# Order of the first round of a set-mixed convolution: logits of the first tiles, the first tile's seed, selection and x tails

## The edit

`SOON` falls from 6 to 4 tiles. The first image pair's logits are made in two parts: of the first 4 tiles behind the first two tiles' head products, with a semaphore of their own, and of the other 14 behind tile 3's first points. The first tile is made like all others, in half-width pairs with a seed, so `op_neg`, its semaphore and its column of the constants go. On VectorE the coupler's tails come ahead of the weights' tails, the selection's chain is mixed with the weights' tails and the seeds, two x tails (the second halves of points 1 and 0) move behind the first tile's halving, and the late selection's steps move forward by one tile or part of one. ScalarE has its large weight head ahead of the two rest heads, and the exponential between the copies of m1. The input of the first half of the first round (`load_res(0, 0)`) is loaded ahead of `rest_fill(0)`, and GpSimd's second bias block stands behind tile 2 in place of tile 0.

```diff
 PIX = 2 * TILES
-SOON = 6
+SOON = 4
 SOON_PIX = 2 * SOON
...
 BIAS_AT = (0, 0, 1, 2, 3, 4)
-BIAS_FIRST_AT = (0, 0, 4, 5, 10, 13)
+BIAS_FIRST_AT = (0, 2, 4, 5, 10, 13)
 TAIL_PARTS = 2
...
 EVEN_TILES = 2
-SEEDED = 1
-NEG_COLS = (K - 1) * PW + SEEDED * P
 POINTS_AT = (5, 6, 7, 8)
...
 logit_done = sem("logit_done")
+logit_soon = sem("logit_soon")
 exp_done = sem("exp_done")
...
         cols = slice(PW + FIRST_PAIRS, PADDED)
-        for part, (done, src) in enumerate(((h_done, v_head), (t_done, v_tail))):
+        for part, (done, src) in enumerate(((h_done, v_head), ((t_rest, t_done)[g], v_tail))):
             wait(done, 2 * g + 2)
...
         first_fill(k, 1)
-    rest_fill(0)
     load_res(0, 0)
+    rest_fill(0)
     rest_fill(1)
...
-    def logits(m):
+    def logits(m, soon=False):
-        pe.wait_ge(h_done, m * NP + 2)
-        pe.wait_ge(t_done, m * NP + 2)
+        if soon:
+            pe.wait_ge(h_zero, 2)
+            pe.wait_ge(t_first, 2)
+            pe.wait_ge(c_tails, 1)
+        else:
+            pe.wait_ge(h_done, m * NP + 2)
+            if isinstance(m, int) and m == 0:
+                pe.wait_ge(t_rest, 2)
+            else:
+                pe.wait_ge(t_done, m * NP + 2)
+        first = isinstance(m, int) and m == 0
         lg = logit_ps.rearrange("p (b t a s) -> p t a b s", b=2, t=TPI, a=2)
-        for t in range(TPI):
+        for t in range(SOON) if soon else range(SOON if first else 0, TPI):
             at = slice(PW + t * P, PW + (t + 1) * P)
...
                                         start=n == 0, stop=n == len(parts) - 1)
-        last.then_inc(logit_done, 1)
+        last.then_inc(logit_soon if soon else logit_done, 1)
...
-    def whole(x, t, dst, fresh, term, rows=range(K)):
...
         def piece(i, term, rows):
-            if i < SEEDED:
-                whole(op[0][:, :, 0, :], i, banks(i)[0], True, term, rows)
-            else:
-                *_, last = shared(0, 0, i, banks(i), True, term, rows)
+            *_, last = shared(0, 0, i, banks(i), True, term, rows)
...
             piece(i, 1, range(K))
+        logits(0, True)
         pe.wait_ge(w_tails[0], K)
...
             piece(2, term, range(K))
-        for i in range(SEEDED, 3):
+        for i in range(3):
             *_, upper, lower = shared(0, 0, i, banks(i), True, 2)
-            upper.then_inc(m1_done, SEEDED + 1 if i == SEEDED else 1)
-            lower.then_inc(m2_done, SEEDED + 1 if i == SEEDED else 1)
-        for i in range(SEEDED):
-            whole(op[0][:, :, 0, :], i, banks(i)[0], True, 2)
-        pe.wait_ge(negated, 1)
-        for i in range(SEEDED):
-            for term in range(len(TERMS)):
-                whole(op_neg, i, banks(i)[1], True, term)
+            upper.then_inc(m1_done, 1)
+            lower.then_inc(m2_done, 1)
...
             pe.wait_ge(ops_in[b][1], (n + 1) * 16 * F_PARTS)
-        if not begin or i >= SEEDED:
-            pe.wait_ge(seeded, n * 2 * TILES + 2 * i + 2 + 2 * LOOK)
+        pe.wait_ge(seeded, n * 2 * TILES + 2 * i + 2 + 2 * LOOK)
         upper, lower = point_pair(b, 1, t, banks(i), False, begin and i == 0)
...
                 first_points(i + 2 - TILES, n + 1)
+            if begin and i == 1:
+                logits(0)
             if more and i == 5:
...
     first_sums()
-    pe.wait_ge(c_tails, 1)
-    pe.wait_ge(t_done, 2)
-    logits(0)
     round_(0, True, True)
...
         act.activation(m1_sb[:, i % LOOK, :], pair[i % SETS_OF_BANKS][:, 0, :], ACT.Copy) \
-            .then_inc(m1_copied, SEEDED + 1 if isinstance(n, int) and n == 0 and i == SEEDED else 1)
+            .then_inc(m1_copied, 1)
...
                 exponentials(0, 1)
+            if n == 0 and i == SUMS_AT[0]:
+                act.wait_ge(t_rest, 2)
             for j in range(2):
...
     first_heads(3, 0)
+    w_heads_of_outer()
     rest_head(1)
     rest_head(0)
-    for k in range(2):
-        act.wait_ge(first_pt[k], 16 * FIRST_PARTS)
-    act.wait_ge(late_loaded, 16)
-    act.activation(op_neg[:, :, :], op[0][:, :, 0, 0:NEG_COLS], ACT.Copy, scale=sign).then_inc(negated, 1)
-    w_heads_of_outer()
     load_ahead(1)
-    for i in range(SEEDED, 3):
-        copy_m1(i, 0)
-    first_heads(2, 1)
+    copy_m1(0, 0)
     exponentials(0, 0)
+    copy_m1(1, 0)
+    first_heads(2, 1)
     first_heads(3, 1)
+    copy_m1(2, 0)
     round_(0, True, True, 3)
...
         signal, base, px = chain(m, part)
-        dve.wait_ge(logit_done, m + 1)
+        if part == 0:
+            dve.wait_ge(logit_soon, 1)
+        else:
+            dve.wait_ge(logit_done, m + 1)
         dve.scalar_tensor_tensor(logit[:, px, :], logit_ps.rearrange("p (q s) -> p q s", s=SETS)[:, px, :], undo[:, 1:2],
...
                 dve.wait_ge(sel_rest, 1)
+            if begin and i == 3:
+                add_up(0, 1)
+                invert(0, 1)
+                sum_again(0, 1)
+                invert_again(0, 1)
             if begin and i < EVEN_TILES:
...
                 weight_sums(0, sel_now_parts, 0)
+                input_tails_of(1, 1, 1)
+                input_tails_of(0, 1, 2)
             if begin and i == 1:
...
             if begin and i == 3:
-                add_up(0, 1)
-                invert(0, 1)
-                sum_again(0, 1)
-                invert_again(0, 1)
-            if begin and i == 4:
                 share_of(0, 1)
...
-    dve.memset(diff_sq[:, :], 0.0).then_inc(seeded, 2 * (LOOK + SEEDED))
+    dve.memset(diff_sq[:, :], 0.0).then_inc(seeded, 2 * LOOK)
     dve.memset(var_eps[:, :], 0.0).then_inc(half_done, SETS_OF_BANKS)
...
                                  v_head[:, k, PW + lo:PW + hi], ALU.mult, ALU.subtract) \
-            .then_inc((t_first, t_done)[part], 1)
+            .then_inc((t_first, t_rest)[part], 1)
...
     input_tails_of(2, 0)
+    coupler_tails()
     for r in range(K):
...
     input_tails_of(3, 0)
-    coupler_tails()
-    input_tails_of(1, 1, 1)
-    input_tails_of(0, 1, 2)
-    w_tails_of_outer()
-    for i in range(SEEDED, 2):
-        seed(i, 0)
     dve.wait_ge(late_loaded, 16)
...
     less_maximum(0, 0)
+    w_tails_of_outer()
+    seed(0, 0)
     add_up(0, 0)
...
     weights(0, sel_now_parts, sel_copied, 0)
+    seed(1, 0)
     round_(0, True, True)
...
         pool.wait_ge(h_done, k + 1)
-        pool.wait_ge(t_done, k)
         cols = slice(PW + FIRST_PAIRS, PW + PAIRS)
...
         pool.tensor_tensor(v_tail[:, k, cols], v_pts[:, k, FIRST_PAIRS:PAIRS], v_head[:, k, cols],
-                           ALU.subtract).then_inc(t_done, 1)
+                           ALU.subtract).then_inc(t_done, 2)
 
```

More of the change, by code:

```diff
@@ L118, in program @@
         lanes_of = [consts[:, 4 * P + 2 * SETS + k:4 * P + 2 * SETS + k + 1] for k in range(2)]
-        late_consts = sb("late_consts", [P, P + SETS + C + 1])
+        late_consts = sb("late_consts", [P, P + SETS + C])
         eye_mat = late_consts[:, 0:P]
@@ L122, in program @@
         bias_all = late_consts[:, P + SETS:P + SETS + C]
-        sign = late_consts[:, P + SETS + C:P + SETS + C + 1]
         turn_half = [sb(f"turn_half{k}", [P, P]) for k in range(2)]
@@ L163, in program @@
         op = [sb(f"op{b}", [P, 2, 2, PADDED], F16) for b in range(2)]
-        op_neg = sb("op_neg", [P, 2, NEG_COLS], F16)
         m1_sb = sb("m1_sb", [P, LOOK, N])
@@ L222, in program @@
         t_first = sem("t_first")
+        t_rest = sem("t_rest")
         late_scaled = sem("late_scaled")
@@ L240, in program @@
         even_done = sem("even_done")
-        negated = sem("negated")
         low_done = sem("low_done")
@@ L347, in _ @@
                 first_fill(k, 1)
+            load_res(0, 0)
             rest_fill(0)
-            load_res(0, 0)
             rest_fill(1)
@@ L787, in _ @@
             first_heads(3, 0)
+            w_heads_of_outer()
             rest_head(1)
             rest_head(0)
-            for k in range(2):
-                act.wait_ge(first_pt[k], 16 * FIRST_PARTS)
-            act.wait_ge(late_loaded, 16)
-            act.activation(op_neg[:, :, :], op[0][:, :, 0, 0:NEG_COLS], ACT.Copy, scale=sign).then_inc(negated, 1)
-            w_heads_of_outer()
             load_ahead(1)
-            for i in range(SEEDED, 3):
-                copy_m1(i, 0)
+            copy_m1(0, 0)
+            exponentials(0, 0)
+            copy_m1(1, 0)
             first_heads(2, 1)
-            exponentials(0, 0)
             first_heads(3, 1)
+            copy_m1(2, 0)
             round_(0, True, True, 3)
@@ L1298 @@
     late_constants = np.concatenate([eye, np.broadcast_to(np.asarray(L0_conv_coupler_b), (P, SETS)),
-                                     np.broadcast_to(np.asarray(L0_conv_bias), (P, C)), side], axis=1)
+                                     np.broadcast_to(np.asarray(L0_conv_bias), (P, C))], axis=1)
     host = {
```

## The program it belongs to

```python
# x: (8, 64, 48, 48); coupler_w: (8, 64, 1, 1); weight: (64, 64, 8, 3, 3); bias: (64,)
v = group_norm(x, groups=32)
logits = conv1x1(v, coupler_w) + coupler_b            # 8 per pixel
sel = softmax(logits, axis=1); sel = sel / sel.sum(axis=1, keepdims=True)
conv = conv3x3(v, w)                                  # 8 * 64 channels
conv = conv.reshape(b, 8, 64, h, w) + bias[None, None, :, None, None]
y = einsum("bschw,bshw->bchw", conv, sel)
out = x + y
```

## Baseline

| what | value |
|---|---|
| device time, median of 3 | 315.82 us (315.69 to 316.06) |
| span of the profiled execution (its device time is not recorded apart from the three above) | 313.6 us |
| TensorE (PE) busy | 306.7 us, 98% |
| VectorE (DVE) busy | 265.0 us, 84% |
| GpSimd (POOL) busy | 228.5 us, 73% |
| ScalarE (ACT) busy | 114.0 us, 36% |
| one seed, multiplication or halving on VectorE (L910, L912, L926, L927, L946) | 0.68 to 0.70 us |
| one bias block on GpSimd (L1190 and L1195) | 0.83 + 1.00 us |
| one finish on GpSimd (L1202, L1206, L1212) | 0.73 + 0.47 + 0.45 us |
| one x tail of the first or second half of the first images on VectorE (L1079) | 0.8 us |
| one load's worth of the later x tails on GpSimd (L1258 and L1261) | 1.15 + 1.27 us |

### Profiler output for the unedited kernel

How to read it: one execution, slowest core, us unless ns; L and a number is a source line. 1 busy time by engine, 2 the same in 40 slices (tenths; PEclk the granted TensorE clock), 3 DMA queues, 4 the chain that set the end, 5 groups by cost and what they waited for, 6 DMA issues and landing times.

```text
span 313.6 us, 7817 instructions
## 1 busy us (share of the span) xinstructions
PE 306.7 (98%) x2898; PEld 146.4 (47%) x2898; DVE 265.0 (84%) x466; ACT 114.0 (36%) x215; POOL 228.5 (73%) x328
## 2 busy tenths in 40 slices
PE   8998999999999999999999999999999999999995
PEld 7634444455444444444544444444544444444443
DVE  4796999698799987888799988888799988888886
ACT  1693473466021164557121164365221111111112
POOL 5502978999995899999943999899944799444443
PEclk9999999999999999999999999999999999999999
DMA  7365260035510830044610640025210470010002
GB/s 246 130 191 148 77 180 1 2 88 155 183 39 2 229 81 2 2 107 124 200 33 0 182 125 0 0 64 155 50 39 0 112 201 0 2 54 24 0 2 76
DMA packets 26094, 25.92 MB, mean 83 GB/s; under 512 B 1617, under 2 KB 21201, under 8 KB 25681
## 3 DMA queue, kind: packets, MB, share of 16 engines
q1 hardware_dynamic: 25632, 22.01, 26.0%
q10 hardware_dynamic: 432, 3.54, 3.3%
HBM read 10.99 MB, written 4.72 MB: 50 GB/s over the span
## 4 chain that ended last, share of the span: by engine, by line
PE 79%; DVE 5%; POOL 2%; issue 2%; ACT 1%; DVEq 0%; POOLq 0%; ACTq 0%
PE pair L413 77%; PE side L400 1%; DVE half L946 1%; DVE pair L910 1%; DVE pair L912 1%; DVE pair L926 1%; DVE high L927 1%; POOL v_pts L1173 1%; PE w_bank L553 0%; POOL quarter L1202 0%; ACT m_sb L708 0%; POOL x_res L1195 0%; POOL mixed L1206 0%; ACT high L691 0%; ACT pair L691 0%
## 5 line engine op out<-in xcount | busy, mean ns | idle before, releaser
L413 PE MATMUL pair<-w_head,op 64*128 64x512 f16 x1716 | 209.2, 376 | 1.7 <-DVE half L946 1.3
L413 PEld LDWEIGHTS pair<-w_head,op 64*128 64x128 f16 x1716 | 83.0, 94 | 103.1 <-DVE half L946 3.4
L413 PE MATMUL pair<-w_tail,op 64*128 64x512 f16 x858 | 115.9, 376 | 0.0
L708 ACT ACTIVATE m_sb<-pair 128x512 f32<-128x512 f32 x71 | 42.3, 596 | 167.6 <-PE pair L413 167.3
L1202 POOL TENSOR_TENSOR quarter<-half 128x256 f32<-128x256 f32 x71 | 52.1, 734 | 48.3 <-DVE half L946 48.3
L413 PEld LDWEIGHTS pair<-w_tail,op 64*128 64x128 f16 x858 | 42.1, 94 | 50.5
L910 DVE TENSOR_TENSOR pair<-pair,m_sb 128x512 f32<-128x512 f32 x71 | 49.3, 695 | 19.1 <-ACT m_sb L708 19.1
L946 DVE TENSOR_TENSOR half<-pair,high 128x512 f32<-128x512 f32 x71 | 49.1, 692 | 10.1 <-ACT high L691 0.9
L926 DVE TENSOR_TENSOR pair<-pair,sel_now 128x512 f32<-128x512 f32 x69 | 48.1, 697 | 7.4 <-PE pair L413 6.0
L912 DVE TENSOR_TENSOR pair<-m_sb,pair 128x512 f32<-128x512 f32 x71 | 48.6, 685 | 0.0
L927 DVE TENSOR_TENSOR high<-pair,sel_now 128x512 f32<-128x512 f32 x69 | 46.9, 680 | 0.0
(11 more groups left out here) (128 smaller groups left out, 161.4 us busy)
## 6 DMA issues: line engine op xcount, KB each, us to landing
x_res<-x_pix SPq DMA_DIRECT2D x8, 576.0 KB, 5.9
op<-v_head SPq DMA_DIRECT2D x28, 150.0 KB, 4.9
op<-v_tail SPq DMA_DIRECT2D x28, 150.0 KB, 3.9
out<-y_out SPq DMA_DIRECT2D x7, 576.0 KB, 3.8
x_raw<-x ACTq DMA_DIRECT2D x3, 1152.0 KB, 6.1
x_raw<-x SPq DMA_DIRECT2D x3, 384.0 KB, 3.9
w_raw<-weight SPq DMA_DIRECT2D x3, 384.0 KB, 7.0
op<-v_head SPq DMA_DIRECT2D x8, 75.0 KB, 2.8
```

The costliest lines, as they stand in the source:

```text
L413: last = nc.tensor.matmul(dst, op[b][lanes, part, j, at:at + P], w[lanes, j, r, :], start=fresh and term == 0 and r == 0, stop=term == 2 a ...
L708: act.activation(m1_sb[:, i % LOOK, :], pair[i % SETS_OF_BANKS][:, 0, :], ACT.Copy) \
```

## Expected

Past the start, TensorE, busy 98%, bounds the kernel; its saving of up to 3.6 us is nearly all lost to waits. Seeds 0.3 to 0.4 us later, less 0.2 for VectorE's lead, give +0.2: 316.0 us, range 314.8 to 317.0.

## Timing with the edit

New time over old: 1.0023, so close to no change.

The kernel after takes 316.75 us (median of 22 runs, 315.15 to 317.42); the kernel before took 315.69 us in 22 runs. The ratio is 1.0023, with a 95% interval of 1.0014 to 1.0033: slower by 0.7 us by the ratio, by 1.1 us by the medians. The range of 314.8 to 317.0 us held it, though the loss is three to five times the 0.2 us of the forecast. The profiled execution took 317.07 us, its span is 315.3 us.

The account below looks back on a forecast made before the run.

Parts of the forecast that it names:

- The first product's saving: First tile on TensorE: its second half-sum, nine full-width products on the negated copy, goes, saving 2.3 us.
- The wait for the first halving: TensorE's start: its 1.30 us wait for the first halving could shrink, as the first tiles' weights begin earlier.
- VectorE 0.2 us earlier at tile 2: VectorE at the second tile's start: two seeds gained, two x tails moved behind the first halving, only 0.2 us earlier.
- GpSimd sets the end: GpSimd's bias blocks and finishes behind the late weights end at 52.9, against 52.5 before; seeds 0.3 to 0.4 us later.
- The risk of the x tails' copy: TensorE's next step waited for this copy, landed just before 26.12; now asked for about 0.5 us later.
- The strongest way to the other side: GpSimd does not hold the seeds and TensorE keeps its 0.9 us lead after the shorter start: 314.9 us.

Follow-up runs that it names:

- the freed block: Kernel after, with GpSimd's second bias block taking the first six pixels' sums so that it need not wait for the late weights: 316.67 us, ratio 1.0047.

## Afterwards

### Why the prediction of a small loss held, and for the wrong reason

The prediction was 316.0 us, 0.2 us of loss: TensorE's saving is lost, since VectorE and above all GpSimd hold tile 9's seeds. The measured time is 316.75 us against 315.69, a ratio of 1.0023. That it lies in the range of 314.8 to 317.0 us is in part luck: the outcome that I thought most likely, within 0.2%, had a chance of 0.44, the slower one that came had 0.28, and the loss is 0.7 to 1.1 us for another reason than the one given.

**What is the main cause.** VectorE makes the two x tails behind the first tile's halving, and TensorE's late logits (of the last 14 tiles) and tile 4's operands need them. They cost TensorE waits of 1.00 us (at the late logits) and 0.73 us (for the transfer to tile 4). With these two tails alone put back ahead of the selection, the stretch from the first product to tile 9's last points is 45.48 us in place of 46.88 (45.74 before), and the runs at full clock take 315.28 us, against 315.42 of the kernel before beside them.

**Why the saving itself did not arrive.** It stands ahead of a wait. TensorE waits 1.54 us for the transfer of the late points' tails. That transfer landed at 25.18 us, and before at about 26.1, so it is no later; but TensorE was ready for it at 23.68, where before its other work had lasted until 26.13. The transfer runs beside the load of the next images and takes 4.0 us (5.2 before). With that load issued 5.2 us later alone it takes 2.1 us, TensorE's wait is 0.83 us, the stretch 45.80 us and the time 315.78 us. That is also 4.2 us later than the load stood before, so no run shows that its move by 1 us, which is part of the change, cost anything. With both the load later and the tails back the stretch is 45.49 us, no better than with the tails back alone: VectorE's seeds then hold TensorE at the same place, for 2.16 us.

**The first product's saving.** I put it at 2.3 us of products on the negated copy. TensorE is busy 2.0 us less up to tile 9. Right to 0.3 us.

**The wait for the first halving.** I said that it could shrink from 1.30 us; it is 0.70 us. Right, but I looked at that wait alone. Four others came up beside it, 0.39, 1.54, 1.00 and 0.73 us, and all idle time in the stretch rose from 1.56 to 4.70 us.

**VectorE 0.2 us earlier at tile 2.** The halving of tile 1 ends at 35.04 us where it ended at 33.98, 0.7 us late with the execution's own 0.35 us taken off. I had counted the x tails at 0.8 us each and the selection's sum at the 0.18 us that it took at this place before. GpSimd is at work there now, its own tails having moved forward to the same time, and the sum took 1.08 us and the two tails 2.11 us together.

**GpSimd sets the end.** This is the step that failed. I had TensorE lead by 0.9 us and wait for GpSimd, the late weights (the mixing weights of the tiles behind the first 4) at 44.1 and GpSimd's two bias blocks and three finishes behind them in 8.8 us (the terms as I wrote them add up to 8.7). The weights came at 44.85, the five pieces of GpSimd took 9.4 us with the hand-over, and it was through with the sixth tile at 54.2 and not at 52.9. The seeds of tile 9 were 1.6 us later, 1.1 with the later start of this execution taken off, not 0.3 to 0.4. And it hardly matters: with GpSimd's power (the next round's deviation) moved from 59.95 to 58.09, TensorE waits for nothing at tile 9, and the kernel still takes 316.75 us, 1.36 more than the kernel before beside it. Only 0.33 us of TensorE's waits hung on GpSimd. TensorE does not lead there, it is 1.1 us behind, by its own waits in the first 37 us; GpSimd's chain is late by the same waits, as it too starts from tile 4. In the sum, "+0.2 us", the term for TensorE was missing: 2.0 us less work against 3.1 us more idle time.

**The risk of the x tails' copy.** I said that the transfer ahead of tile 0's last points, which landed just before 26.12, would be asked for 0.5 us later, and gave that no time. The reading is right, the risk had the wrong reason: the transfer was asked for 0.3 to 0.4 us later and landed 0.9 us earlier. What I did not set against it is that TensorE would reach it 2.4 us earlier: 2.4 less 0.9 is the wait of 1.54 us.

**The strongest way to the other side,** that TensorE keeps a lead of 0.9 us, did not come about: there was no lead.

### What to carry to other kernels

When work is taken off the busiest engine, write down for each of its next starts what it waits for after the change, transfers too; the work saved ahead of a wait that stays is worth nothing. An operand made late has its transfer behind it (here 2 us of VectorE and 3.2 us of transfer ahead of tile 4), so a piece moved off the critical chain of one tile must be held against the first consumer of its result. And a long chain of waits through another engine is not proof that this engine holds the kernel: move its last link and see.

### What the runs showed of the hardware

A VectorE instruction with its inputs in SBUF can stand still while GpSimd works. After, with the sum over 128x8 values of the selection and GpSimd's tail beside it in the timeline:

```profile
29.63 1.28 POOL L1247 TENSOR_TENSOR v_tail<-v_pts,v_head 128x576 f16<-128x576 f32 x1
29.85 1.08 DVE L888 TENSOR_TENSOR sel_now<-top,total 128x8 f32<-128x8 f32 x1
```

The sum ends at 30.93, GpSimd's instruction at 30.91. The same sum over 128x28 values at 44.30, with GpSimd waiting, took 0.19 us. The Trainium skill, "SBUF — State Buffer", section "Who interferes with whom", says that a VectorE instruction with two inputs in SBUF contends with a GpSimd instruction that reads SBUF, and that the ports they share are an exclusive lock; the trace agrees. VectorE's operations with an operand in PSUM kept their 0.69 us beside GpSimd, as the halving at 29.24 beside GpSimd's scaling that began at 28.34.

A small transfer is slower beside a large load. The two 75 KB transfers of the late points' tails took 3.2 and 4.0 us from issue to landing in the kernel after, and 2.0 and 2.1 us with the 1152 KB load of the next images issued behind them.

TensorE's clock may fall after a wait of 2.16 us in the start: mean clocks of 0.992 to 0.995 were seen in 4, 6 and 6 of 12 runs of the three kernels with that wait, in none of the 22 of the kernel after with 1.54 us, none of the 6 with the power moved and 1.58 us, and in 2 of 8 with the freed block and 1.45 us. So these runs show no length of wait at which it falls. The granted clock went from 2.4 to 1.2 GHz for most of 26.2 to 30.0 us in one of them (0.55 of full speed on the mean), and such runs took 1.2 to 1.5 us more in the median. The Trainium skill, "TensorE: Matmul & The Clock Gate", Part 1, names 1.2 and 2.4 GHz as the two states that one sees, and says that one and the same kernel runs a different number of matrix products at the lower one from run to run; the two groups of runs agree. A saving on TensorE that turns into idle time in one piece can so cost more than it saved.
